# Six places instead of three for the split first weights of the MLP's products, split in pairs, and T3 and T4 formed one chunk later

**Profiler page.** One profiled execution on the slowest core, in us unless ns is written; L12 is line 12 of the kernel. 1 busy time (PEld: TensorE's weight loads), 2 busy tenths in 40 slices (PEclk: granted clock), 3 DMA queues, 4 the chain that ended last, 5 costly groups with the idle time before them and its releaser, 6 DMA issues.

```text
span 487.3 us, 6248 instructions
## 1 busy us (share of the span) xinstructions
PE 472.1 (97%) x2112; PEld 377.9 (78%) x2112; DVE 305.5 (63%) x530; ACT 239.2 (49%) x448; POOL 208.4 (43%) x240
## 2 busy tenths in 40 slices
PE   7999999999997999999999999999999999999995
PEld 7887777766765878888788888888888888888884
DVE  3673876644677777576998898966959513412133
ACT  5889867776565667555343144324725530032300
POOL 6565553645453587776877000020005342134321
PEclk9999999999999999999999999999999999999998
DMA  7621122012201525442322346411310000100001
GB/s 244 233 87 42 51 83 65 23 65 86 83 23 69 150 88 187 155 151 93 131 98 86 120 147 215 157 45 43 109 43 1 0 1 21 65 3 0 1 20 66
DMA packets 14431, 40.80 MB, mean 84 GB/s; under 512 B 2368, under 2 KB 2368, under 8 KB 14400
## 3 DMA queue, kind: packets, MB, share of 16 engines
q1 hardware_dynamic: 14400, 40.41, 25.1%
HBM read 38.30 MB, written 2.10 MB: 83 GB/s over the span
## 4 chain that ended last, share of the span: by engine, by line
PE 89%; DVE 4%; ACT 4%; issue 2%; POOL 1%; POOLq 0%; DVEq 0%; ACTq 0%
PE psA L1674 8%; PE psA L1675 8%; PE psA L1458 7%; PE psA L1460 7%; PE psB L1684 4%; PE psB L1683 4%; PE psA L1464 4%; PE psA L1466 3%; PE psA L1649 3%; PE psA L1652 3%; PE psA L1653 3%; PE psB L1652 3%; PE psB L1649 3%; PE psB L1653 3%; PE psA L1446 2%; PE psA L1451 2%
## 5 line engine op out<-in xcount | busy, mean ns | idle before, releaser
L1674 PE MATMUL psA<-xT_h,q_gu 128*128 128x512 f32 x176 | 70.1, 398 | 0.0
L1675 PE MATMUL psA<-xT_l,q_gu 128*128 128x512 f32 x176 | 69.1, 393 | 0.0
L685 POOL TENSOR_SCALAR var<-mv 128x1 f32<-128x1 f32 x16 | 4.9, 304 | 127.1 <-DVE mv L1091 127.1
L1062 ACT ACTIVATE gate_t<-psA 128x512 f32<-128x512 f32 x22 | 13.1, 597 | 75.1 <-PE psA L1675 75.1
L837 POOL TENSOR_TENSOR int_l<-prod_t,int_h 128x512 fp32r<-128x512 f32 x22 | 28.9, 1314 | 43.6 <-ACT int_h L1067 43.6
L1410 DVE TENSOR_TENSOR prod_t<-gate_t,psA 128x512 f32<-128x512 f32 x22 | 15.1, 688 | 48.9 <-PE psA L1675 46.3
L747 POOL TENSOR_TENSOR beta<-wsum,beta 128x512 fp32r<-128x512 f32 x28 | 36.2, 1314 | 21.3 <-ACT beta L913 21.3
L1674 PEld LDWEIGHTS psA<-xT_h,q_gu 128*128 128x128 f32 x176 | 33.1, 188 | 8.2
L1675 PEld LDWEIGHTS psA<-xT_l,q_gu 128*128 128x128 f32 x176 | 33.1, 188 | 7.4
L1684 PE MATMUL psB<-q_dn,int_l 128*128 128x512 f32 x88 | 34.3, 389 | 0.0
L1683 PE MATMUL psB<-q_dn,int_h 128*128 128x512 f32 x88 | 34.2, 389 | 0.0
(11 more groups left out here) (255 smaller groups left out, 1352.5 us busy)
## 6 DMA issues: line engine op xcount, KB each, us to landing
raw<-in_f_gu_t SPq DMA_DIRECT2D x22, 512.0 KB, 3.7
raw<-in_w_gu_t SPq DMA_DIRECT2D x14, 512.0 KB, 3.4
raw<-in_f_dn_t SPq DMA_DIRECT2D x10, 512.0 KB, 3.4
raw<-in_w_gu_t SPq DMA_DIRECT2D x14, 256.0 KB, 2.7
raw<-in_w_dn_t SPq DMA_DIRECT2D x7, 512.0 KB, 4.2
raw<-in_w_in_t SPq DMA_DIRECT2D x5, 512.0 KB, 4.1
x<-in_hidden SPq DMA_DIRECT2D x8, 256.0 KB, 4.6
out<-x SPq DMA_DIRECT2D x8, 256.0 KB, 2.0
```

Of the source, the lines that this page charges most:

```text
L1674: nc.tensor.matmul(ps, w, seq(xT_h, k, b), start=k == 0, stop=False)
L1675: done = nc.tensor.matmul(ps, w, seq(xT_l, k, b), start=False, stop=k == KD - 1)
```

**Old kernel.**

| what | value |
| --- | --- |
| median of three runs | 489.49 us (489.32 to 489.83) |
| the profiled execution, its own time | 489.02 us |
| its span | 487.3 us |
| TensorE busy | 472.1 us, 97% |
| VectorE busy | 305.5 us, 63% |
| ScalarE busy | 239.2 us, 49% |
| GpSimd busy | 208.4 us, 43% |
| TensorE in the chain that ended last | 89% |
| DMA | 40.80 MB, mean 84 GB/s |

**Task.**

```python
# layer: x = layernorm(x + attn_block(x)); x = layernorm(x + ffn_block(x));  x is (2, 512, 512) float32
def attn_block(hidden_states, ...):                 # D_INNER 512, 4 heads of 128, state 128, INTER 1792, CHUNK 128
    res = hidden_states
    h = rmsnorm(hidden_states, ln1_w)
    h = res + mamba2(h, w_in, conv_w, conv_b, A_log, D, dt_bias, w_out)
    res = h
    h2 = rmsnorm(h, ln2_w)
    mlp = silu(h2 @ gate_w.T) * (h2 @ up_w.T) @ down_w.T
    return res + mlp

def mamba2(x, ...):
    zxbcdt = x @ w_in.T
    z, xs, Bs, Cs, dt = jnp.split(zxbcdt, ...)
    # causal convolution of 4 taps and silu on xs, Bs, Cs; dt = softplus(dt + dt_bias); a = dt * -exp(A_log)
    ...
    Ldec = jnp.where(tri, jnp.exp(cs[..., :, None] - cs[..., None, :]), 0.0)   # the decay within a chunk
    att = jnp.einsum('bchqn,bchkn->bchqk', Cc, Bc) * Ldec
    Yd = jnp.einsum('bchqk,bchkp->bchqp', att, Xdt)
    states = jnp.einsum('bchq,bchqn,bchqp->bchpn', dec_end, Bc, Xdt)
    _, prev = jax.lax.scan(step, S0, ...)                                      # state from chunk to chunk
    Yo = jnp.einsum('bchqn,bchpn,bchq->bchqp', Cc, prev, jnp.exp(cs))
    Y = Yd + Yo + D * xh
    return (Y * silu(z)) @ w_out.T

def ffn_block(x, ...):                              # 1376 hidden units, weights rounded to -1, 0, 1 times a scale
    return bitlinear(bitlinear(x, w_gate) * bitlinear(x, w_up), w_down)
```

**Modification.** The ring of alpha gets six places: three old ones that lie over the input weights, and three new ones in memory that is free during the input projections, for which the scratch of the dynamic DMA is set to 1024. Tiles 0, 1 and 2 are loaded and split in the three input projections of sequence 1 before its last one; the tiles 3 to 10 are split two at a time in the odd half steps 1, 3, 5 and 7, behind the step's decay. T3 and T4 of a turned chunk, their high and low parts, are no longer formed with T1 and T2 but behind the decay of the next odd half step (the third chunk's in half step 8, the last chunk's after the scan). The copy of B22's high part moves from the step "trest" to the step "thigh", so that the PSUM bank of the turn no longer depends on T3 and T4. The rest of the diff, left out, puts `alpha(f)` in the place of `alpha[:, f % GA_SLOTS]`.

```diff
@@ -118,8 +118,8 @@
             steps += [("silu", 1, j - 2), ("silu", 1, j - 1)]
         if j in (0, 1, 2, 3, 5, 7):
             steps.append(load(*sums.pop(0)))
-        if j == NX + NZ - 2:
-            steps.append(load("ga", 0))
+        if j >= NX + NZ - 4 and j < NX + NZ - 1:
+            steps.append(load("ga", j - (NX + NZ - 4)))
         if j == NX:
             steps.append(("until", 1, 0))
     assert not parts
@@ -131,34 +131,36 @@
         before, after, last = later.pop(0)
         first, second = [("p1", s)], [("p2", s - 1)] if s >= 1 else []
         turned = [c for kind, *_, c in after if kind == "turn2"]
+        thigh = [("thigh", c) for c in turned]
+        if s % 2 == 1 and s < NX + NZ - 1:
+
+            before = before + held + [load("ga", s + 2), load("ga", s + 3)]
+            held = []
         if s == NX + NZ - 2:
-            steps += before + first + after + second + last + held + [load("ga", s + 2)]
+            steps += before + first + after + second + last + held
         elif s == NX + NZ - 1:
-            steps += before + first + after + second + [("thigh", NC - 1), ("gsplit", 0, 0)]
+            steps += before + first + after + second + thigh + [("gsplit", 0, 0)]
         elif s == SCAN_ACT:
-            steps += before + second + after + first + last + held
+            steps += before + second + after + first + last
         elif s == 0:
-            steps += before + after + [load("ga", 1)] + first + last
+            steps += before + after + first + last
         elif turned and s < NX + NZ - 3:
-            steps += before + first + [("turn2", 1, *turned), ("thigh", *turned), ("trest", *turned)] + second
+            steps += before + first + [("turn2", 1, *turned)] + thigh + second
             steps += [step for step in after if step[0] != "turn2"] + [("tlow", *turned)] + last
-            held = [("tlast", *turned), load("ga", s + 2)]
         else:
             steps += before + first
             for step in after:
                 steps.append(step)
                 if step[0] == "turn2":
-                    steps += [("thigh", step[2]), ("trest", step[2])]
-            steps += second + [("tlow", c) for c in turned] + [("tlast", c) for c in turned] + last + held
-        if not turned or s >= NX + NZ - 3:
-            held = []
-        if s + 2 < NPRE - 1 and not held:
-            steps.append(load("ga", s + 2))
+                    steps += thigh
+            steps += second + [("tlow", c) for c in turned] + last
+        if turned:
+            held = [("t34", *turned), ("trest", *turned), ("tlast", *turned)]
         if s in (0, 2, 4, 6):
             steps.append(load(*sums.pop(0)))
         if s == NX + NZ - 2:
             steps.append(load("gb", 0))
-    steps += [("p1", NPRE - 1), ("trest", NC - 1), ("tlow", NC - 1), ("tlast", NC - 1), ("a22", 0), ("gsplit", 0, 1),
+    steps += [("p1", NPRE - 1), ("t34", NC - 1), ("tlow", NC - 1), ("trest", NC - 1), ("tlast", NC - 1), ("a22", 0), ("gsplit", 0, 1),
               ("p2", NPRE - 2), load("gb", 1), ("a22", 1), ("p2", NPRE - 1)]
     assert not later and NPRE == NX + NZ + 1
 
@@ -264,7 +266,7 @@
 SCHEDULE, LOADS = build_schedule()
 RAW_SLOTS = 3
 DN_EARLY = 9
-GA_SLOTS = 3
+GA_SLOTS = 6
 A22_SLOTS = 3
 ACT_SLOTS = 4
 
@@ -389,12 +391,14 @@
         xn, ln1_sb, wdt = overlay(("xn", 61440, [P, NT, D], F32), ("ln1_sb", 77824, [P, D], F32),
                                   ("wdt", 79872, [P, KD, P], F32R))
 
-        tT_h, tT_l, alpha, act, beta, a22, wsum, u_t, v_t, c12, q8 = overlay(
+        tT_h, tT_l, alpha_late, act, beta, a22, wsum, u_t, v_t, c12, q8 = overlay(
             ("tT_h", 0, [P, 3, 2, L], F32R), ("tT_l", 12288, [P, 3, 2, L], F32R),
-            ("alpha", 24576, [P, GA_SLOTS, 2, L], F32R), ("act", 36864, [P, FM, 2, L], F32),
+            ("alpha_late", 24576, [P, GA_SLOTS // 2, 2, L], F32R), ("act", 36864, [P, FM, 2, L], F32),
             ("beta", 94208, [P, 2, 2, RAW], F32R), ("a22", 110592, [P, A22_SLOTS, 2, 2 * P], F32R),
             ("wsum", 116736, [P, 2, RAW], F32), ("u_t", 124928, [P, 2, L], F32), ("v_t", 129024, [P, L], F32),
             ("c12", 131072, [P, L], F32), ("q8", 133120, [P, FF, RAW], FP8))
+
+        (alpha_early,) = overlay(("alpha_early", 144640, [P, GA_SLOTS // 2, 2, L], F32R))
 
         dn_early, act_hl, dn_late = overlay(("dn_early", 0, [P, DN_EARLY, 2, D], F32R),
                                             ("act_hl", 94208, [P, ACT_SLOTS, 2, L], F32R),
@@ -534,6 +538,10 @@
         def chunk(c):
             return slice(c * P, (c + 1) * P)
 
+        def alpha(f):
+            slot = f % GA_SLOTS
+            return alpha_early[:, slot] if slot < GA_SLOTS // 2 else alpha_late[:, slot - GA_SLOTS // 2]
+
         def load_number(*load):
             return LOADS.index(load)
 
@@ -886,11 +894,11 @@
                     n = at[0]
                     f = LOADS[n][1]
                     raw_arrived(s, n)
-                    if f < GA_SLOTS:
+                    if f >= GA_SLOTS:
+                        s.wait_ge(*done_p("p2", f - GA_SLOTS))
+                    elif f >= GA_SLOTS // 2:
                         s.wait_ge(*done_a(("in", NB - 1, 7)))
-                    else:
-                        s.wait_ge(*done_p("p2", f - GA_SLOTS))
-                    nc.scalar.activation(alpha[:, f % GA_SLOTS, 0, :], raw[:, n % RAW_SLOTS, 0:KD * P], ACT.Copy)\
+                    nc.scalar.activation(alpha(f)[:, 0, :], raw[:, n % RAW_SLOTS, 0:KD * P], ACT.Copy)\
                         .then_inc(ga_high, 1)
                 elif kind == "load" and LOADS[at[0]][0] == "gb":
 
@@ -930,12 +938,13 @@
                     c = at[0]
                     s.wait_ge(t_ready, 2 * c + 1)
                     nc.scalar.activation(tT_h[:, 0:2, :, chunk(c)], t_f[:, 0:2], ACT.Copy).then_inc(t_high, 1)
+                    nc.scalar.activation(xT_h[:, 2:4, chunk(NC + c)], turned_b1(c)[:, 2:4, :], ACT.Copy)\
+                        .then_inc(t_high, 1)
                 elif kind == "trest":
 
                     c = at[0]
                     s.wait_ge(t_ready, 2 * c + 2)
                     nc.scalar.activation(xT_h[:, 0:2, chunk(NC + c)], t_f[:, 3], ACT.Copy)
-                    nc.scalar.activation(xT_h[:, 2:4, chunk(NC + c)], turned_b1(c)[:, 2:4, :], ACT.Copy)
                     nc.scalar.activation(tT_h[:, 2, :, chunk(c)], t_f[:, 2], ACT.Copy).then_inc(t_high, 1)
                 elif kind in ("turn1", "ln1t") or step[:2] == ("turn2", 0):
 
@@ -1110,6 +1119,8 @@
                     v.wait_ge(*done_b(step))
                     link(nc.vector.tensor_tensor(t_f[:, 0], b12, xT_f[:, 0:2, chunk(c)], ALU.subtract))
                     nc.vector.tensor_tensor(t_f[:, 1], b22, t_f[:, 0], ALU.subtract).then_inc(t_ready, 1)
+                elif kind == "t34":
+                    c = at[0]
                     v.wait_ge(t_ready, 2 * c + 1)
                     nc.vector.tensor_tensor(t_f[:, 3], t_f[:, 1], xT_f[:, 0:2, chunk(c)], ALU.subtract)
                     nc.vector.tensor_tensor(t_f[:, 2], xT_f[:, 2:4, chunk(c)], t_f[:, 1], ALU.subtract)\
@@ -1117,10 +1128,10 @@
                 elif kind == "tlow":
 
                     c = at[0]
-                    v.wait_ge(t_high, 2 * c + 1)
+                    v.wait_ge(t_high, 3 * c + 1)
                     nc.vector.tensor_tensor(tT_l[:, 0:2, :, chunk(c)], t_f[:, 0:2],
                                             tT_h[:, 0:2, :, chunk(c)].bitcast(F32), ALU.subtract).then_inc(t_low, 1)
-                    v.wait_ge(t_high, 2 * c + 2)
+                    v.wait_ge(t_high, 3 * c + 2)
                     job = ("turn2", 1, c)
                     nc.vector.tensor_tensor(xT_l[:, 2:4, chunk(NC + c)], turned_b1(c)[:, 2:4, :],
                                             xT_h[:, 2:4, chunk(NC + c)].bitcast(F32), ALU.subtract)\
@@ -1128,7 +1139,7 @@
                 elif kind == "tlast":
 
                     c = at[0]
-                    v.wait_ge(t_high, 2 * c + 2)
+                    v.wait_ge(t_high, 3 * c + 3)
                     nc.vector.tensor_tensor(xT_l[:, 0:2, chunk(NC + c)], t_f[:, 3],
                                             xT_h[:, 0:2, chunk(NC + c)].bitcast(F32), ALU.subtract)
                     nc.vector.tensor_tensor(tT_l[:, 2, :, chunk(c)], t_f[:, 2],
...
-    nc = bacc.Bacc("TRN2", target_bir_lowering=False, num_devices=1)
+    nc = bacc.Bacc("TRN2", target_bir_lowering=False, num_devices=1, dynamic_dma_scratch_size=1024)
```

More of the change, by code:

```diff
@@ L1141, in _ @@
                     raw_arrived(v, n)
-                    nc.vector.tensor_tensor(alpha[:, f % GA_SLOTS, 1, :], raw[:, n % RAW_SLOTS, 0:KD * P],
-                                            alpha[:, f % GA_SLOTS, 0, :].bitcast(F32), ALU.subtract)\
+                    nc.vector.tensor_tensor(alpha(f)[:, 1, :], raw[:, n % RAW_SLOTS, 0:KD * P],
+                                            alpha(f)[:, 0, :].bitcast(F32), ALU.subtract)\
                         .then_inc(ga_low, 1)
```

(4 more changed lines are left out.)

**Effect.** Change in run time: -0.47%.

| | kernel before | changed kernel |
| --- | --- | --- |
| median of the first set of runs | 489.66 us (6 runs, 489.32 to 490.97) | 487.47 us (6 runs, 487.14 to 488.28) |
| ratio to before, 95% interval | | 0.9953 [0.9938, 0.9968] |
| the profiled execution, its span | 489.02 us, 487.3 us | 488.02 us, 486.3 us |
| TensorE busy | 472.1 us | 473.8 us |

By the ratio the change makes the kernel 0.47% faster, and by the medians 2.2 us; 485.2 us was forecast, within a range of 483.9 to 487.6. A second set of runs gave 487.47 us again, against 490.40 us for the kernel before: 0.994 [0.9917, 0.9964].

The account below looks back on a forecast made before the run. The prediction took TensorE, busy for 97% of the span, to bound the kernel: 489.5 - 5.7 (alpha waits) + 0.3 (new turn wait) + 1.1 (VectorE's odd steps or beta's splits) = 485.2 us, range 483.9 to 487.6.

Parts of the forecast that it names:

- All four waits for alpha go: Scan of sequence 1: TensorE's four waits for alpha splits by ScalarE or VectorE all vanish, 5.7 us won.
- The next turn (the transposes of the normalized chunk on TensorE) waits about 0.3 us for its normalization: Turn behind p1(7): p1(7) ends its issue near 155.75 us, VectorE's normalization at 155.90 us; about 0.3 us new wait.
- Another 1.1 us lost to VectorE's fuller odd steps or to beta's splits: Odd half steps: 3.0 us of VectorE work before the turn's differences; 1.1 us lost there or at beta's GpSimd splits.
- The sum: Whole kernel: 489.5 - 5.7 + 0.3 + 1.1 = 485.2 us.
- The rival with its price: Three odd steps: VectorE delays residual sum, normalization, turn, 2 us each; 6.9 us in all, 490.7 us; slower given 0.05.

**Why the prediction was right in its direction and too high in its gain.**

**The measured outcome and its main cause.** The kernel went from 489.66 to 487.47 us. The six places for the split weights alpha, and their splits in pairs, are the gain: alone they took 484.02 us, where the kernel before took 490.23 us in the same set of runs, 6.2 us less. The whole change won 2.9 us in its second set of runs (490.40 to 487.47 us), so the moved T3 and T4 took about 3.3 us of the gain back; alone they took 490.55 us and won nothing. They did so through VectorE's order. T1 to T4 are four differences that VectorE forms for each chunk of the scan, and with the low parts of T3 and T4 the moved work is a group of four subtractions. In half step 7 the second chunk's group, 3.3 us from 153.66 to 156.98 us, came in front of the residual sum of the last chunk (the addition behind the output projection), and in half step 8 the third chunk's, 4.2 us from 162.70 to 166.91 us, in front of the last chunk's T1. ScalarE copies T1 and T2 before it copies the finished product p1(10), in its fixed order, and TensorE stood 2.2 us for that copy, ahead of the product p2(10). With the third chunk's T3 and T4 put back behind their turn the kernel took 484.91 us, with the first and second chunk's put back instead 484.14 us: only both moves in series use up the slack.

**All four waits for alpha go: right.** The forecast took them as 5.7 us. No wait for alpha is left in this stage. The size came out too: in the records of the kernel before and of the kernel with alpha alone the span fell from 487.3 to 482.1 us, 5.2 us, while the warm-up (thirty transposes on TensorE at the start, the same in both) took 5.35 us instead of 4.86 us, 0.5 us more: together 5.7 us.

**The next turn (the transposes of the normalized chunk on TensorE) waits about 0.3 us for its normalization: right in kind and size.** That turn began 0.22 us late, and the last one 0.17 us, 0.4 us in all.

**Another 1.1 us lost to VectorE's fuller odd steps or to beta's splits: the step that failed.** The forecast saw 3.0 us of VectorE's work in front of the turn's differences in each odd half step and allowed 1.1 us of it. Measured were 2.2 us in one stand. What it missed above all is that the third chunk's group did not go to an odd step but to the even half step 8, directly in front of the last chunk's T1. With that group alone put back, TensorE stood 1.1 us for the last turn and nowhere for e(10), the copy of p1(10); so the odd steps by themselves cost about what was allowed, and the rest came with half step 8.

The size of an odd step was misread as well. The forecast took the stretch from 155.90 to 157.59 us of the kernel before for T3, T4 and their low parts. It held the two low parts alone, and one of them was long; T3 and T4 stood further ahead:

```profile
146.85 0.83 DVE L1114 TENSOR_TENSOR t_f<-t_f,xT_f 128x256 f32<-128x256 f32 x1
147.60 1.51 DVE L1115 TENSOR_TENSOR t_f<-xT_f,t_f 128x256 f32<-128x256 f32 x1
...
155.82 0.42 DVE L1132 TENSOR_TENSOR xT_l<-t_f,xT_h 128x256 fp32r<-128x256 f32 x1
156.16 1.50 DVE L1134 TENSOR_TENSOR tT_l<-t_f,tT_h 128x256 fp32r<-128x256 f32 x1
```

In the changed kernel the group and the two alpha splits took 4.5 us in half step 7 (153.66 to 158.19 us) and 5.4 us in half step 5 (141.91 to 147.26 us), not 3.0 us. In each of them VectorE waits 0.79 us for ScalarE's high parts, because nothing else stands between. And the groups stand in two odd steps, 5 and 7, not three.

**The sum.** 5.7 us won, 2.2 and 0.4 us lost: 3.1 us. The forecast gain was 4.3 us. The records agree with 3.1 us. In the second record of the changed kernel the span fell from 487.3 to 485.7 us, 1.6 us, while the warm-up took 6.33 us instead of 4.86 us, 1.5 us more. In the first record the span fell by 1.0 us: 0.7 us more of warm-up (5.57 us), and about 1.5 us for nine matmul intervals from 170.81 to 174.46 us, which took 3.65 us instead of 9 x 0.23 us. The granted clock was 0.50 from 171 to 173 us, which is 1.2 GHz. The medians of the two sets give 2.2 and 2.9 us.

**The rival with its price.** The strongest way to the other side was VectorE late for the residual sum, and with it the next normalization and turn, 2 us in each of three steps. Its first link came about: the residual sum came at 158.98 us, though the next product had begun on TensorE at 157.07 us, so that the output projection was done. But the turn behind it lost 0.17 us. The 2.2 us were lost once, on the path through the last chunk's T1, and the earlier steps show no new wait. Where the third chunk's group was put back, the rival's way is the one that is left, at 1.1 us, once.

**VectorE and GpSimd.** In the changed kernel one subtraction of the second chunk's group (L1126) lasted 1.51 us from 154.00 us, while GpSimd's residual addition ran from 153.82 to 155.22 us, both with two operands in SBUF; it ended 0.29 us after that addition. Three of the four in the third chunk's group lasted 0.94, 0.96 and 1.34 us and each ended 0.28 to 0.29 us after a GpSimd instruction. The kernel with alpha alone has the same line (L1120) both ways: 0.42 us at 157.35 us, with GpSimd at rest, and 1.50 us at 164.00 us, beside GpSimd's addition of 163.93 to 165.22 us. The Trainium skill, page "SBUF — State Buffer", section "Who interferes with whom", says that a VectorE instruction with two SBUF inputs contends with a GpSimd instruction that reads SBUF, and calls the shared port pair an exclusive lock. By that rule the trace agrees: 0.42 us of work took 1.51 us beside such an instruction. No run here moved GpSimd's addition away, so it is read from the overlap and not tested alone. It is no matter of the move alone either: the second chunk's four subtractions took 0.42, 1.51, 0.42 and 0.42 us in the changed kernel, and 0.42, 0.42, 0.42 and 1.52 us in the kernel with alpha alone. The third chunk's did become dearer by it.

**What stays open.** Why the clock fell to 1.2 GHz behind the 2.2 us stand in one record and not in the other, which had the same stand, no run tells. The effect of the smaller DMA scratch alone was not run either; it is a part of every kernel here that has the six places. The medians of the kernel with alpha alone and of the changed kernel are further apart (3.3 us) than the waits that only the latter has (2.2 and 0.17 us); the lower clock in half of the changed kernel's runs may be a part of this, which isn't shown.

**What to carry to other kernels.**

Work that is taken off one engine's critical place lands in front of something else on the same in-order engine; follow the chain of that engine through to the end of the stage, also through the one iteration that is handled specially. Look as well at what the other engines do at the new place: the third chunk's four subtractions took 0.94, 0.96, 1.34 and 0.41 us there, with GpSimd busy, and 0.41 to 0.42 us each in the places right behind its T1 and T2, with GpSimd at rest. When a forecast takes a price from a stretch of a trace, read every instruction in that stretch. When a change has two parts, time each alone: here the one was worth more than the whole.

**What the runs showed of the hardware.**

A VectorE subtraction of 128x256 float32 with both inputs in SBUF took 0.41 to 0.42 us with GpSimd at rest and up to 1.52 us beside a GpSimd addition of 128x512; in the changed kernel the long ones ended 0.28 to 0.29 us after the GpSimd instruction. The thirty transposes of the warm-up, the same in every kernel, took from 4.86 to 6.36 us in the records, so up to 1.5 us of a span can differ for no reason of the change.
